# A Mamba2 mixer on Trainium2: the skip term on VectorE, the gate's product on GpSimd, the first norm on ScalarE

### What does this kernel compute?

```python
xn = _layernorm(x)
...
y = _chunked_ssd(x, dt, A, Bm, Cm)
y = y + x * D[None, None, :, None]          # skip term, one factor per head
y = y.reshape(b, l, D_INNER)
y = y * jax.nn.silu(z)                      # gate
y = y * jax.lax.rsqrt(jnp.mean(y * y, axis=-1, keepdims=True) + EPS) * norm_w
return y @ W_out.T
```

### What does the change do?

VectorE takes the sum out of PSUM with four `scalar_tensor_tensor`, one for each 128 channels, which add `xc * d_skip` and write `ysum` in SBUF; GpSimd multiplies `ysum` by `zs`; the matmuls with `skip_diag`, and its making, are gone. The first norm of blocks 1 to 3 (12 tiles) is done by ScalarE as `rstd * x + shift1`, and VectorE makes `shift1 = -mean * rstd` in two small operations.

```diff
@@ GpSimd
-            nc.gpsimd.tensor_tensor(skip_diag[:], ident[:]..., d_skip[:]..., ALU.mult).then_inc(diag_set, 1)
+            def gate_product(c):
+                b, tok = c // CH, slice(c % CH * P, (c % CH + 1) * P)
+                pool.wait_ge(ysum_ready, c + 1)
+                pool.wait_ge(zs_ready, Z_AHEAD + CH * b)
+                if not b:
+                    pool.wait_ge(ring_act, taken_by_act("z", 0, KI - 1))
+                wait(pool, out_mm, c - 1)
+                wait(pool, squares_ready, c - 1)
+                nc.gpsimd.tensor_tensor(gated[:, c % 2], ysum[:], zs[:, b % 2, :, tok], ALU.mult).then_inc(gated_ready, 1)
                 if c >= 1 and not projects_first(c):
                     y_scale(c - 1)
+                gate_product(c)
                 if c == 1:
                     first_scale(slice(2 * CH, NT), 7, 4)
                 if c + 1 < NC:
                     weigh(c + 1)
@@ ScalarE
+            def first_norm(b):
+                act.wait_ge(ring_mm, SLOT["tr", b - 1, HALVES - 1] + 1)
+                act.wait_ge(shift_set, min(b, 2))
+                for j in range(CH):
+                    t = b * CH + j
+                    nc.scalar.activation(xn[:, j, :], x[:, t, :], ACT.Identity, bias=shift1[:, t:t + 1], scale=rstd[:, t:t + 1]).then_inc(xn_ready, 1)
-                    wait(act, y_mm, CH * (b - 1))
+                    wait(act, ysum_ready, CH * (b - 1))
             gate_silus(0, Z_AHEAD)
+            first_norm(1)
             taken(slots_0["z"][2:])
...
+                if j == CH - 2 and b + 1 < NB and c < NC:
+                    first_norm(b + 1)
                 taken(slots(c, 2))
@@ VectorE
+            def first_shift(tiles, scales):
+                dve.wait_ge(rstd_first, scales)
+                nc.vector.scalar_tensor_tensor(shift1[:, tiles], mv[:, tiles, 0], -1.0, rstd[:, tiles], ALU.mult, ALU.mult).then_inc(shift_set, 1)
@@ gate(c)
                 dve.wait_ge(y_mm, c + 1)
-                dve.wait_ge(zs_ready, Z_AHEAD + CH * b)
-                wait(dve, out_mm, c - 1)
-                wait(dve, squares_ready, c - 1)
-                nc.vector.tensor_tensor(gated[:, c % 2]..., psum[:, B_YD:B_YO + 1, 0:2 * P]..., zs[:, b % 2, :, tok]..., ALU.mult).then_inc(gated_ready, 1)
+                wait(dve, gated_ready, c)
+                for k in range(KI):
+                    bank, col = (B_YD, B_YO)[k // 2], k % 2 * P
+                    i = nc.vector.scalar_tensor_tensor(ysum[:, k, :], xc[:, b % 2, k, tok], d_skip[:, k:k + 1], psum[:, bank, col:col + P], ALU.mult, ALU.add)
+                i.then_inc(ysum_ready, 1)
@@ the step's loop
-            dve.wait_ge(rstd_first, 4)
-            first_norm(1)
+            first_shift(slice(CH, 2 * CH), 4)
...
+                if c == 2:
+                    first_shift(slice(2 * CH, NT), 6)
...
-                if beyond and j == 2:
-                    first_norm(b + 1)
@@ TensorE, chunk_back(c)
-                pe.wait_ge(diag_set, 1)
-                wait(pe, gated_ready, c)
-                for k in range(KI):
-                    bank, col = (B_YD, B_YO)[k // 2], k % 2 * P
-                    nc.tensor.matmul(psum[:, bank, col:col + P], skip_diag[:, k, :], xc[:, b % 2, k, tok], start=k % 2 == 0, stop=False)
+                wait(pe, ysum_ready, c)
                 wait(pe, state_ready, c)
                 pe.wait_ge(off_ready, c + 1)
...
-                        i = nc.tensor.matmul(y_place(h), state[...], c_off[...], start=False, stop=False,
+                        i = nc.tensor.matmul(y_place(h), state[...], c_off[...], start=m < 2, stop=False,
```

More of the change, by code:

```diff
@@ L357, in mixer_phase @@
         stats, mv, rstd = sb("stats", [P, NT, 6]), sb("mv", [P, NT, 2]), sb("rstd", [P, NT])
+        shift1 = sb("shift1", [P, NT])
         stats2, mv2, var2, rstd2 = sb("stats2", [P, 6]), sb("mv2", [P, NC, 2]), sb("var2", [P, NC]), sb("rstd2", [P, NC])
@@ L388, in mixer_phase @@
         scan = sb("scan", [P, 2 * NH * P + 4 * DI])
-        skip_diag = sb("skip_diag", [P, KI, P])
+        ysum = sb("ysum", [P, KI, P])
         factors = scan[:].rearrange("p (r n) -> p r n", r=RANK)
@@ L413, in mixer_phase @@
         mix_hi_ready, bias_set = sem("mix_hi_ready"), sem("bias_set")
-        stats_in, rstd_first = sem("stats_in"), sem("rstd_first")
+        stats_in, rstd_first, shift_set = sem("stats_in"), sem("rstd_first"), sem("shift_set")
         own_set, wq_hi_ready = sem("own_set"), sem("wq_hi_ready")
@@ L430, in mixer_phase @@
             "seg_ready", "xw_ready", "state_dec", "zs_ready", "off_ready", "sums_ready", "yvar_ready", "yr_ready", "rstd2_ready", "rope_step", "rope_done"))
+        ysum_ready = sem("ysum_ready")
         pow2_step, own_mm, own_out = sem("pow2_step"), sem("own_mm"), sem("own_out")
@@ L531, in _ @@
             pool.wait_ge(small_in, 16)
-            nc.gpsimd.tensor_tensor(skip_diag[:], ident[:].unsqueeze(1).broadcast_to([P, KI, P]), d_skip[:].unsqueeze(2).broadcast_to([P, KI, P]),
-                                    ALU.mult).then_inc(diag_set, 1)
             nc.gpsimd.tensor_tensor(off_left[:], ones[:, 0:NS].unsqueeze(1).broadcast_to([P, 2 * CH, NS]),
@@ L875, in first_norm @@
             def first_norm(b):
-                wait(dve, ring_mm, SLOT["tr", b - 1, HALVES - 1] + 1 if b else 0)
-                if b == 2:
-                    dve.wait_ge(rstd_first, 6)
                 for j in range(CH):
@@ L1001, in gate @@
                 dve.wait_ge(y_mm, c + 1)
-                dve.wait_ge(zs_ready, Z_AHEAD + CH * b)
-                if not b:
-                    dve.wait_ge(ring_act, taken_by_act("z", 0, KI - 1))
-                wait(dve, out_mm, c - 1)
-                wait(dve, squares_ready, c - 1)
-                nc.vector.tensor_tensor(gated[:, c % 2].rearrange("p (a k) l -> p a k l", a=2),
-                                        psum[:, B_YD:B_YO + 1, 0:2 * P].rearrange("p a (k l) -> p a k l", k=2),
-                                        zs[:, b % 2, :, tok].rearrange("p (a k) l -> p a k l", a=2), ALU.mult).then_inc(gated_ready, 1)
+                wait(dve, gated_ready, c)
[3 more added lines that the diff above has]
+                i.then_inc(ysum_ready, 1)
             def next_state(c):
@@ L1314, in off_lines @@
                 pe.wait_ge(l_ready, 3 * n + 2)
-                pe.wait_ge(diag_set, 2)
+                pe.wait_ge(diag_set, 1)
                 pe.wait_ge(seg_ready, 2 * b + 2)
@@ L1350, in chunk_back @@
                         h, rows = side * HG + m, slice(side * NS, (side + 1) * NS)
-                        i = nc.tensor.matmul(y_place(h), state[rows, m * HD:(m + 1) * HD], c_off[rows, m * P:(m + 1) * P], start=False, stop=False,
+                        i = nc.tensor.matmul(y_place(h), state[rows, m * HD:(m + 1) * HD], c_off[rows, m * P:(m + 1) * P], start=m < 2, stop=False,
                                              tile_position=(side * NS, h % 2 * HD))
```

### What does the profiler show before the change?

The page is one execution under the profiler, slowest core; times in us unless marked ns, Lnnn a source line. Parts: engine busy times, 40 slices in busy tenths (PEclk is TensorE's granted clock), DMA queues, the critical chain, the costliest instruction groups (busy, mean ns, idle before and its releaser), DMA issues. The chain is left out here.

```text
span 424.8 us, 9124 instructions; the slowest of 8 cores (420.5 to 424.8 us)
## 1 busy us (share of the span) xinstructions
PE 386.8 (91%) x3284; PEld 305.7 (72%) x3284; DVE 303.2 (71%) x670; ACT 223.7 (53%) x468; POOL 204.9 (48%) x242
## 2 busy tenths in 40 slices
PE   4899788989799997999969899979899999999995
PEld 1767576868688786887747778747678777787784
DVE  3698449998787997979645674687777777776633
ACT  2256653527654377553683223366356656666653
POOL 9330322695354655646656764164144454445430
PEclk9799699999999999999979999998899999999998
DMA  7930000000000000000000000042112222223000
GB/s 186 323 117 15 0 2 2 1 2 0 2 2 0 3 0 2 2 2 0 2 1 2 2 2 0 2 146 65 39 38 77 76 77 75 76 77 89 26 1 26
DMA packets 7791, 16.54 MB, mean 39 GB/s; under 512 B 1219, under 2 KB 4164, under 8 KB 7620
## 3 DMA queue, kind: packets, MB, share of 16 engines
q1 hardware_dynamic: 7600, 15.93, 12.6%
q10 hardware_dynamic: 148, 0.04, 0.0%
HBM read 15.70 MB, written 0.26 MB: 38 GB/s over the span
## 5 line engine op out<-in xcount | busy, mean ns | idle before, releaser
L1914 ACT ACTIVATE probs<-psum 128x512 f32<-128x512 f32 (+1 forms) x80 | 44.2, 553 | 39.2 <-PE psum L1778 21.8
L210 DVE TENSOR_REDUCE part_max<-psum 128x1 f32<-128x512 f32 (+1 forms) x80 | 48.9, 630 | 19.2 <-PE psum L197 14.6
L1694 POOL TENSOR_TENSOR ex_lo<-ex_raw,ex_hi 128x768 fp32r<-128x768 f32 x22 | 41.1, 1869 | 44.3 <-ACT ex_hi L1886 44.2
L904 DVE SCALAR_TENSOR_TENSOR conv<-pre,small,conv 128x512 f32<-128x512 f32 x60 | 52.0, 920 | 0.4
L558 POOL TENSOR_TENSOR scan<-scan,decay 128x512 f32<-128x512 f32 x16 | 28.3, 1769 | 43.3 <-DVE scan L989 43.3
L104 PE MATMUL psum<-stage 128*128 128x512 f32 (+1 forms) x80 | 34.7, 434 | 2.9 <-DVE stage L886 2.3
L751 ACT ACTIVATE scan<-psum 128x512 f32<-128x512 f32 x32 | 19.1, 598 | 30.0 <-PE psum L1308 29.6
L106 PE MATMUL psum<-stage 128*128 128x512 f32 (+1 forms) x80 | 32.5, 407 | 0.0
L105 PE MATMUL psum<-stage 128*128 128x512 f32 (+1 forms) x80 | 32.5, 406 | 0.0
L1711 POOL TENSOR_TENSOR h_lo<-gated,h_hi 128x256 fp32r<-128x256 f32 x22 | 16.2, 736 | 30.6 <-ACT h_hi L1962 30.5
L1386 PE MATMUL psum<-wo,y_gated 128*128 128x256 f32 x128 | 30.4, 380 | 0.0
(11 more groups left out here) (286 smaller groups left out, 1147.6 us busy)
## 6 DMA issues: line engine op xcount, KB each, us to landing
ex_raw<-in_experts SPq DMA_DIRECT2D x22, 384.0 KB, 3.2
scan<-in_factors SPq DMA_DIRECT2D x1, 2048.0 KB, 16.3
x<-in_u SPq DMA_DIRECT2D x3, 512.0 KB, 18.7
xc<-in_w_xbc SPq DMA_DIRECT2D x1, 640.0 KB, 8.5
zs<-in_w_zdt SPq DMA_DIRECT2D x1, 520.0 KB, 6.9
x<-in_u SPq DMA_DIRECT2D x2, 256.0 KB, 4.1
wo<-in_w_out SPq DMA_DIRECT2D x1, 512.0 KB, 19.9
k_parts<-in_w_own SPq DMA_DIRECT2D x1, 274.0 KB, 6.5
```

Source lines behind the costliest of these rows:

```text
L210: nc.vector.tensor_reduce(s.part_max[:, p % 2, sp % SPH, first // BANK:first // BANK + 1], s.psum[:, MAX_BANKS[u], 0:w], AX, ALU.max).then ...
L904: nc.vector.scalar_tensor_tensor(conv[:, n, :], pre[:, n, w:w + BLK], conv_w[:, n, w:w + 1], conv[:, n, :], ALU.mult, ALU.add).then_inc(co ...
L1694: nc.gpsimd.tensor_tensor(w_lo[:, e % WRING, :], w_raw[:, e % RAWS, :], w_hi[:, e % WRING, :].bitcast(F32), ALU.subtract).then_inc(w_lo_re ...
L1914: nc.scalar.activation(probs[:, n % PRING, 0:w], psum[:, B_S + n % 2, 0:w], ACT.Exp, scale=float(DH) ** -0.5).then_inc(prob_ready, 1)
```

### How fast was the old version?

| what | value |
|---|---|
| time, median of 3 runs | 426.69 us (426.59 to 466.15) |
| time of the profiled execution | 426.57 us |
| its span, slowest core (all 8: 420.5 to 424.8) | 424.8 us |
| TensorE matmul busy | 386.8 us (91%) |
| VectorE busy | 303.2 us (71%) |
| ScalarE busy | 223.7 us (53%) |
| GpSimd busy | 204.9 us (48%) |

### What was predicted before the run?

TensorE was taken to set the chunk steps' pace, VectorE close behind and the limit after the change. 426.7 us less 8.4 gain plus 2 latency gave 420.3; predicted 420.5 us, range 414.5 to 427.5.

### What happened to the run time?

The kernel needs nearly the same time, 0.35% more.

The changed kernel takes 427.61 us in the median of 20 runs (426.45 to 429.72), beside 426.54 us for the kernel before on the same chips. In some executions the cores of one die run at a lower granted clock and take some per cent longer, and ratios leave these out. The ratio is 1.0035, with a 95% interval of 1.0024 to 1.0046: slower by about 1.5 us (0.0035 x 426.5), where 6 us less were forecast. The profiled execution took 428.11 us; its slowest core has a span of 426.4 us.

The account below looks back on a forecast made before the run.

Parts of the forecast that it names:

- The gain: Chunk steps, TensorE: eight matmul records fewer a chunk, 1.05 us, 16.8 us over 16 chunks; about half, 8.4 us, reaches the time.
- The sum costs VectorE 6.8 us more: Chunk steps: the 0.69 us product becomes four 128x128 operations out of PSUM, about 1.1 us, adding 16 x 0.43 us.
- The first norm gives back 7.9 us: VectorE loses 12 norm tiles at about 0.66 us, which gives back 7.9 us.
- VectorE stays even: VectorE is left about even, at some 88% to 92% of the stretch, and becomes the limit as TensorE drops to 83%.
- GpSimd's product is only 2 us of latency: 16 GpSimd products of about 1.3 us; only the last chunk shows the added latency, about 2 us.
- its rival: GpSimd's products delay VectorE's convolution steps out of SBUF by say 15 us, giving 433 us; no chance of its own stated.
- GpSimd has idle time: GpSimd is in order but idle for part of each chunk; the gated rows are needed only in the next step.
- ScalarE has time for the norm: ScalarE takes the first norm with idle time to spare, being busy 23.6 of 40 us.

### Why was the prediction wrong?

The main cause: the product that went to GpSimd reads and writes 128x512 in SBUF, and while it and VectorE's SBUF operations overlap, VectorE's become longer, and TensorE waits longer for VectorE's rows. A product of that size alone, added to the kernel before with its result unused, made it 0.68% slower (2.9 us), and TensorE's waits for those rows went from 9.2 to 12.5 us on one core. Leaving the product out of the changed kernel made that 0.96% faster (4.1 us, some 2.3 to 5.9 with the intervals), and took 2.8 us off the same waits and 1.2 us off the wait for GpSimd's folded squares.

The second cause: only part of what the missing matmuls save gets through. VectorE ends the steps that close a block, and there TensorE, coming earlier, waited for the finished row: 8.6 us instead of 4.6. That wait stayed at 8.0 us with the product left out, and fell to 5.9 with the matmuls put back.

Point by point:

- The gain: the matmuls taken away are 16.8 us, and half of it, 8.4 us, reaches the time. The size was nearly right (0.85 us a step where TensorE sets the pace, for 1.05), the share was too high. With the four matmuls put back as filler, the changed kernel went from 1.0035 to 1.0132 of before, so they are worth 4.1 us, a quarter, net of what the clock takes. Only the steps in which nothing else was late handed it on: 12.29 to 11.43 us from chunk 4 to 5, but 15.43 to 18.08 us from chunk 2 to 3.
- The sum costs VectorE 6.8 us more. Right in the total, 11.0 to 17.7 us, and partly by luck: each of the four operations took 343 ns where 280 were assumed, but they overlap. The sum is also what the slower step from chunk 6 to 7 points at (13.90 to 15.60 us, and still 15.14 with the product left out).
- The first norm gives back 7.9 us, so VectorE stays even, and GpSimd's product is only 2 us of latency. The step that failed. The norm gave 4.8 us in the chunk steps, since 4 of its 12 tiles lie ahead of them. Above all, the sum left out what GpSimd does to VectorE: three untouched kinds of operation grew by 9.1 us (41.7 to 45.1, 18.9 to 22.5, 11.8 to 13.9 us). VectorE had 11 us more, not none. The forecast named this contention as its rival but had nothing for it in its sum, where the product stood at 2 us and costs 2.9 to 4.1. It also took VectorE for 88% to 92% busy from its two busiest stretches; over all the chunk steps it was 80%.
- GpSimd has idle time, so the place of the product in its queue costs nothing before the last chunk. Right in part. Three powers of one column a chunk, which held the queue for twice as long as the extra product, made the kernel before no slower (0.994), though they also moved GpSimd's other products away from VectorE's, and made the step from chunk 2 to 3 1.0 us longer, against 1.2 with the product. How much of the product's cost is the queue there stays open. And in the changed kernel the squares hang on the product, and TensorE waited once for 1.2 us for them, early in the mixer. What the last chunk added wasn't measured by itself. At the mixer's end, where the powers cost nothing and the product 2.0 us, what costs is the overlap with an instruction that moves a whole tile. The forecast's rival put 15 us on it; 2.9 to 4.1 us were measured.
- ScalarE has time for the norm. Right, as far as single dies show: with the norm back on VectorE the cores of one die took 427.8 us in the median, against 425.2 us, at nearly the same clock (0.958 and 0.955).
- What the prediction didn't see: TensorE's granted clock. The steps' waits became longer and its work less, and the eight cores' mean clock fell from 0.970 to 0.953 in the profiled executions, with stretches of a few us at half clock behind the long waits. Filler matmuls placed only into the waits brought it to 0.972 and the time down by 0.37%, 1.6 us.

In sum: everything in the change but the missing matmuls costs 5.6 us, the product being 2.9 to 4.1 of them, the matmuls give 4.1 us net of the clock, and 1.5 us are left.

The time is that of the slowest core, and this hides a part. The median core took 424.7 us in the changed kernel, 417.8 with the product left out, 421.3 with fillers in its waits; in the kernel before, on other chips, 422.0, and 425.9 with the product added. There the product is worth 4 to 7 us and the fillers 3.4. The two overlap, as without the product the mean clock also rose, from 0.955 to 0.964.

The Trainium skill, "SBUF — State Buffer", section "Who interferes with whom", says that a VectorE instruction with two SBUF inputs contends with a GpSimd instruction that reads SBUF, and one with a single SBUF input outside the two-port modes doesn't. The traces agree: 1260 to 1500 ns for the product of two SBUF tiles, 688 to 689 ns for the one that takes its large input from PSUM. The same section has the loser blocked for the whole instruction of the other. Beside the powers of one column, 0.7 us each and read from SBUF too, the convolution steps kept their 0.75 us (five steps of one core); for these the measurement decides.

### What carries over to other kernels?

Work that moves to GpSimd is not free because GpSimd is idle. Count the SBUF operations of VectorE that will run beside it, and price them at their length with a neighbour (here a convolution step takes 1206 ns for 741), above all where TensorE waits for VectorE. And when work is taken from a TensorE at 92%, count the gain only in the steps in which it sets the pace, and look at what its new waits do to the clock.

### What did the hardware show beside that?

- TensorE's clock reacted to short waits. On the timeline of the changed kernel it was at half, the lower of its two levels (1.2 of 2.4 GHz), right behind a wait of 1.2 and one of 2.6 us; in the kernel before it stayed at full behind the one wait of 1.3 us at that place. In one execution of the changed kernel without its product, two cores differed by 10.4 us in span (413.4 and 423.8) at 0.979 and 0.942. The time is that of the core with the worst clock.
- More work can make a kernel faster: 48 useless powers on GpSimd gave 0.6%. They moved its products away from VectorE's, and both engines gained: 1.06 us for 1.95 on GpSimd, 0.29 for 1.13 on VectorE.
